# All transposes by DMA, and the output projection at the end of its step, in a two-attention language-model block

## The chip, the cores and the metric

The kernel runs on one core of a Trainium2 chip. The core has five engines, each with its own in-order queue of instructions: TensorE (PE in the profile; PEld is its weight load), VectorE (DVE), ScalarE (ACT), GpSimd (POOL) and SyncE (SP), which here only issues DMAs. They meet through semaphores. The metric is the device time of one execution in microseconds (us), less is better.

## The reference

128 sequences of 128 tokens each go through one block of width 256:

```
h = weight[token_ids]                       # 50257 x 256 table
h = h + attn(layernorm(h))                  # 16 heads of 64, band of 64 keys, biases, Wo
h = h + ffn(layernorm(h))
# ffn: 16 heads of 16, unmasked attention, z @ Wo, l2 norm, z @ Wff, l2 norm, exact gelu
```

Every product that counts is made with operands split into two fp16 parts, hi and lo: hi*hi + hi*lo + lo*hi, three matmuls for one.

## The kernel before

The work goes in groups of T = 4 sequences, 32 groups (NG). It is a software pipeline with an order written out by hand: an iteration `it` has 8 steps, in each step every engine does the jobs that the table AT puts there, for up to four groups at different depths (`SPAN`). `AT["wo"] = 6 + 2t` means that the output projection of sequence t comes 6 + 2t steps after its group's step 0. Steps 0, 2, 4, 6 are even steps, the others odd. All engines run the same steps in the same order, each in its own queue:

- The first attention goes by eight windows w (one sequence, eight heads). In step w TensorE makes the scores once roughly (`for_max`), VectorE reduces them to the negative maximum (`neg_max`, L666), TensorE makes them again in full (`scores`) and adds the maximum, ScalarE exponentiates (L536). GpSimd masks and splits them in the next step (L361 to L375, `e_hi`, `e_lo`); then comes the product with v (`pv`), which VectorE divides by the row sum into `o_f`, TensorE transposes (`o`), and ScalarE and VectorE split into `oT_hi`, `oT_lo`.
- `wo` is the output projection (24 matmuls of 256 columns). VectorE adds the residual to it (`h2`, L616) and does the statistics of the second norm; GpSimd takes the power (L395, L398); ScalarE writes the normed `x2` (L521); TensorE transposes it (`x2T`).
- The second attention: `qk2` projects, its k half is put into zero-padded blocks by 8 small DMAs (`k2p`, L304), `scores2` makes a head's scores with three matmuls, VectorE takes the maximum (L681), ScalarE the exponential (`f`, L501), VectorE the sums (`sums`: L644, L649) and the scaled values `v2n` (L654), TensorE `z`, then `wf`.
- Projections `k`, `q`, `v` of a later group fill each step.

A step has two parts on TensorE: `for_max`, the jobs of FIRST, `scores` and `scores2`; then the jobs of SECOND and the second maximum (`less_max2`). In even steps before:

```
FIRST = [["x2T", "k", "wo"], ...]
SECOND = [["z", "pv", "q", "v", "o"], ...]
```

VectorE's order in an even step is neg_max, x2T_lo, k_lo, the sums up to v2n, the work behind `wo`, the second maximum, then the results of part two. Every TensorE job writes one of four PSUM banks of `ring` in turn, and waits until the job that last used it has been read (`done`). In step 4 GpSimd gathers the residual rows of the next group with four indirect DMAs (L424), after a wait on `done["wo"]` of the fourth sequence of the group before it; the masks of the window of step 4 stand behind them in its queue.

Of the kernel before, what the change touches and what calls it, by code (L numbers as in the profile page):

```python
# [4 lines left out]
F32 = mybir.dt.float32  # L5
# [14 lines left out]
def tower_kernel(nc, tok, table, wq, bq, wk, bk, wv, bv, wo, bo, wq2, wk2, wv2, wo2, wff, out):  # L20
# [28 lines left out]
          "o": [w + 1 for w in range(W)],  # L49
# [11 lines left out]
    FIRST = [["x2T", "k", "wo"], ["qk2", "k", "xT", "wf"]]  # L61
    SECOND = [["z", "pv", "q", "v", "o"], ["v2", "pv", "q", "v", "o"]]
# [16 lines left out]
    STEADY = [job for s in range(STEPS) for part in range(2) for job in jobs(s, SPAN, part)]  # L79
# [3 lines left out]
    def before_on_bank(it, kind, d, n):  # L83

        now = LOOP[0] if not isinstance(it, int) else it
        runs = [(now - i, k, dd, m) for i in (1, 0) for s in range(STEPS) for part in range(2)
                for k, dd, m in jobs(s, live_in(now - i), part)]
        here = runs.index((now, kind, d, n))
        same = [x for x in runs[:here] if BANK[x[1], x[3]] == BANK[kind, n]]
        if not same:  # L90
            return None
        when, k, dd, m = same[-1]
        return k, dd + now - when, m

    ctx = ExitStack()
    with ctx:  # L96
# [24 lines left out]
        rows_1 = sb("rows_1", [1, 2, D], F32)  # L121
# [5 lines left out]
        xn = sb("xn", [P, T, D], F32)  # L127
# [3 lines left out]
        x2 = sb("x2", [P, 2, D], F32)  # L131
# [4 lines left out]
        xT_hi = sb("xT_hi", [P, 2, DC, N], F16)  # L136
        xT_lo = sb("xT_lo", [P, 2, DC, N], F16)
# [33 lines left out]
        c_row, bo_row = rows_1[:, 0], rows_1[:, 1]  # L171
# [10 lines left out]
        st_wff, wo2T, st_wf = [in_lo[:, i * 512:(i + 1) * 512].rearrange("p (c n) -> p c n", c=DC) for i in range(3)]  # L182

# [27 lines left out]
        xn_ok = sem("xn_ok")  # L211
        ln2_st = sem("ln2_st")
# [16 lines left out]
        k2_in = [sem(f"k2_in{b}") for b in range(2)]  # L229
        k2_zero = sem("k2_zero")  # L230
# [37 lines left out]
        def _(sp):  # L268
# [13 lines left out]
            sp.wait_ge(k2_zero, 1)  # L282

            def iteration(it, live):
                for s in range(STEPS):
# [5 lines left out]
                    if s == 2 and 0 in live:  # L291
# [3 lines left out]
                        sp.dma_start(idx2[:], tok[:, bass.ds(it * T, T)]).then_inc(idx2_in, 16)  # L295
                    for d, t in at("qk2", s, live):
# [25 lines left out]
        def _(pool):  # L322
# [29 lines left out]
            nc.gpsimd.memset(k2p[:], 0.0).then_inc(k2_zero, 1)  # L352

            def iteration(it, live):
                for s in range(STEPS):
# [23 lines left out]
                    if s == 0 and -1 in live:  # L379
                        pool.wait_ge(idx_in, count(it, 16, -1, 16))  # L380
                        ge(pool, xn_ok, count(it, T, -1, 0))
# [11 lines left out]
                    for d, t in at("wo", s, live):  # L393
# [48 lines left out]
        def _(act):  # L442
# [13 lines left out]

            def taken(it, kind, d, n):
                act.wait_ge(made[kind], count(it, PER[kind], d, n + 1))
                b = RG[:, BANK[kind, n]]
                if kind == "xT":  # L460
                    nc.scalar.activation(xT_hi[:, (it - d) % 2, :, 2 * n * P:2 * (n + 1) * P].rearrange("p c (t n) -> p t c n", t=2),
                                         b.rearrange("p (t c n) -> p t c n", t=2, c=DC),
                                         ACT.Copy).then_inc(high[kind], 1)
                elif kind == "x2T":
                    nc.scalar.activation(x2T_hi[:].rearrange("p c n -> p (c n)"), b[:, 0:D],
                                         ACT.Copy).then_inc(high[kind], 1)
                elif kind == "z":
# [9 lines left out]
                elif kind == "o":  # L477
                    e, t = n // T, n % T
                    nc.scalar.activation(oT_hi[:, t, e * C4:(e + 1) * C4].rearrange("p c n -> p (c n)"), b,
                                         ACT.Copy).then_inc(high[kind], 1)  # L480
                elif kind == "qk2":
                    ge(act, s2_ps, count(it, W, d, 2 * n - 2))
                    ge(act, k2_in[n % 2], count(it, 2 * 128, d, n // 2 * 128))
                    nc.scalar.activation(qk2[:, n % 2, 0], b, ACT.Copy).then_inc(high[kind], 1)
# [19 lines left out]
            def normed(it, d, t):  # L504

                act.wait_ge(ln1_sh, count(it, 1, d, 1))
                ge(act, made["xT"], count(it, T // 2, d, 0))
                nc.scalar.activation(xn[:, t], rows[:, t], ACT.Identity, scale=rstd[:, 0, t:t + 1],
                                     bias=shift[:, 0, t:t + 1]).then_inc(xn_ok, 1)

            def iteration(it, live):
                for s in range(STEPS):
                    for d, v in before(s, live, "s2"):
                        exp2(it, d, v)
                    for kind, d, n in jobs(s, live, 0):
                        if kind != "wo":
                            taken(it, kind, d, n)
                    for d, t in before(s, live, "wo"):
                        act.wait_ge(ln2_sh, count(it, T, d, t + 1))
                        ge(act, made["x2T"], count(it, T, d, t - 1))  # L520
                        nc.scalar.activation(x2[:, t % 2], h2[:, t], ACT.Identity, scale=rstd[:, 1, t:t + 1],  # L521
                                             bias=shift[:, 1, t:t + 1]).then_inc(x2_ok, 1)
# [26 lines left out]
        def _(dve):  # L549
# [19 lines left out]
            def rest(it, kind, d, n):  # L569

                b = RG[:, BANK[kind, n]]
# [4 lines left out]
                if kind == "xT":  # L576
                    at_n = slice(2 * n * P, 2 * (n + 1) * P)
                    nc.vector.tensor_tensor(xT_lo[:, (it - d) % 2, :, at_n].rearrange("p c (t n) -> p t c n", t=2),
                                            b.rearrange("p (t c n) -> p t c n", t=2, c=DC),
                                            xT_hi[:, (it - d) % 2, :, at_n].rearrange("p c (t n) -> p t c n", t=2),  # L580
                                            ALU.subtract).then_inc(done[kind], 1)
                elif kind in ("x2T", "z"):
                    lo, hi = (x2T_lo, x2T_hi) if kind == "x2T" else (zT_lo, zT_hi)
                    nc.vector.tensor_tensor(lo[:].rearrange("p c n -> p (c n)"), b[:, 0:D],
                                            hi[:].rearrange("p c n -> p (c n)"), ALU.subtract).then_inc(done[kind], 1)
# [332 lines left out]
```

## Time and profile before

| | |
|---|---|
| median of 3 runs | 3139.97 us (3139.48 to 3140.38) |
| the profiled execution | 3140.25 us, of which 3138.5 us lie between its first and last instruction |
| mean granted TensorE clock | 0.990 of full speed |
| busy share | PE 97%, DVE 77%, POOL 60%, ACT 56% |

The busy shares are means over the whole run. A row of a timeline gives the start in us, the duration in us, the engine, line and operation; the start of the next row minus its own start is what the engine's pace costs. A bracket at the end is idle time of the engine and what ended it.

### The profile page before, as it was taken

The page shows a single profiled execution, that of the slowest core. Times are in us where ns is not written, and L with a number is a line of the kernel's source. Part 1 is how long each engine was busy: PE and PEld are TensorE (multiplying, and loading weights), DVE is VectorE, ACT ScalarE, POOL GpSimd, SP SyncE. Part 2 cuts the span into 40 slices and gives each one's busy share as a digit, 9 for nine tenths or more (in the row PEclk, how much of TensorE's full clock was granted, in tenths as well). Part 3 has the DMA queues.
Part 4 walks back from the last instruction along what each step waited for, and adds up shares of the span by engine and source line. Part 5 has one row for each costly group of instructions (what it writes and reads, how often), then busy time and mean ns, then how long its engine had stood idle before and what let it go on. Part 6 is the DMA issues. An engine that isn't in the chain of part 4 may idle for free. (4 is left out here: it accounts for less than half of the span.)

```text
span 3138.5 us, 103877 instructions
## 1 busy us (share of the span) xinstructions
PE 3028.7 (97%) x43982; PEld 2085.8 (66%) x43982; DVE 2404.0 (77%) x4621; ACT 1766.9 (56%) x3212; POOL 1897.2 (60%) x1913
## 2 busy tenths in 40 slices
PE   3999999999999999999999999999999999999985
PEld 1567666666666666666666666666666666666663
DVE  3678777778777778777778777778777777777774
ACT  2455655655655555655655655555555555655643
POOL 2656566666566666566666566666566666566561
PEclk8999999999999999999999999999999999999998
DMA  2001001111001111001111001111001110001000
GB/s 84 15 22 34 21 28 34 35 29 33 22 28 34 35 30 32 22 28 34 35 29 32 21 28 34 36 31 31 22 27 34 35 33 29 22 28 34 29 28 28
DMA packets 98960, 96.27 MB, mean 31 GB/s; under 512 B 33985, under 2 KB 85442, under 8 KB 98498
## 3 DMA queue, kind: packets, MB, share of 16 engines
q1 hardware_dynamic: 86210, 56.06, 5.9%
q0 software_dynamic: 12288, 33.57, 3.7%
q8 instruction: 349, 5.72, 0.8%
q14 instruction: 113, 0.93, 0.1%
HBM read 39.20 MB, written 16.78 MB: 18 GB/s over the span
## 5 line engine op out<-in xcount | busy, mean ns | idle before, releaser
L375 POOL TENSOR_TENSOR e_lo<-e_f,e_hi 128x1024 f16<-128x1024 f32 x256 | 545.2, 2130 | 21.9
L536 ACT ACTIVATE e_f<-scores 128x1024 f32<-128x1024 f32 x256 | 262.0, 1023 | 333.3 <-PE scores L818 308.7
L361 POOL TENSOR_SCALAR_AFFINE_SELECT e_f<-e_f 128x1024 f32<-128x1024 f32 x256 | 281.6, 1100 | 220.0 <-ACT e_f L536 219.4
L472 ACT ACTIVATE q_hi<-ring,bias_qk 128x512 f16<-128x512 f32 x256 | 175.9, 687 | 399.7 <-PE ring L700 399.7
L700 PE MATMUL ring<-xT_hi,w_hi 128*128 128x512 f16 x1024 | 390.4, 381 | 6.9 <-DVE oT_lo L598 5.0
L700 PE MATMUL ring<-xT_lo,w_hi 128*128 128x512 f16 x1024 | 390.1, 381 | 0.0
L700 PE MATMUL ring<-xT_hi,w_lo 128*128 128x512 f16 x1024 | 389.9, 381 | 0.0
L588 DVE SCALAR_TENSOR_TENSOR q_lo<-ring,bias_qk,q_hi 128x512 f16<-128x512 f32 x256 | 191.9, 750 | 204.8 <-ACT q_hi L472 204.7
L681 DVE TENSOR_REDUCE neg_max<-scores 128x8 bf16<-128x1024 f32 x256 | 312.0, 1219 | 22.6 <-PE scores L848 22.1
L588 DVE SCALAR_TENSOR_TENSOR k_lo<-ring,bias_qk,k_hi 128x512 f16<-128x512 f32 x256 | 192.3, 751 | 160.8 <-ACT k_hi L472 160.5
L644 DVE TENSOR_REDUCE sum<-f 128x8 f32<-128x1024 f32 x256 | 309.6, 1209 | 4.6 <-ACT f L501 4.6
L666 DVE TENSOR_REDUCE neg_max<-scores 128x8 bf16<-128x1024 f32 x256 | 310.9, 1215 | 0.5 <-PE scores L810 0.5
L472 ACT ACTIVATE k_hi<-ring,bias_qk 128x512 f16<-128x512 f32 x256 | 175.9, 687 | 214.0 <-PE ring L700 214.0
L372 POOL CAST e_hi<-e_f 128x1024 f16<-128x1024 f32 x256 | 265.3, 1036 | 50.7 <-POOL e_f L366 50.7
L395 POOL TENSOR_TENSOR rstd<-rstd,pow_half 128x1 f32<-128x1 f32 x128 | 71.7, 560 | 344.2 <-DVE rstd L625 344.2
L700 PE MATMUL ring<-wo_hi,oT_hi 128*128 128x256 f16 x1024 | 279.6, 273 | 0.0
L700 PE MATMUL ring<-wo_hi,oT_lo 128*128 128x256 f16 x1024 | 279.6, 273 | 0.0
L700 PE MATMUL ring<-wo_lo,oT_hi 128*128 128x256 f16 x1024 | 279.6, 273 | 0.0
L501 ACT ACTIVATE f<-scores 128x1024 f32<-128x1024 f32 x256 | 263.2, 1028 | 8.7 <-PE scores L856 5.1
L593 DVE TENSOR_TENSOR v_lo<-ring,v_hi 128x512 f16<-128x512 f32 x256 | 177.0, 692 | 105.8 <-ACT v_hi L475 103.0
L475 ACT ACTIVATE v_hi<-ring 128x512 f16<-128x512 f32 x256 | 152.8, 597 | 155.9 <-PE ring L700 155.9
L607 DVE TENSOR_TENSOR o_f<-ring,rsum 128x256 f32<-128x256 f32 x512 | 217.4, 425 | 17.6
(156 smaller groups left out, 9243.8 us busy)
## 6 DMA issues: line engine op xcount, KB each, us to landing
k2p<-qk SPq DMA_DIRECT2D x1024, 16.0 KB, 1.8
h<-h SPq DMA_DIRECT2D x32, 512.0 KB, 3.6
out_dram<-y SPq DMA_DIRECT2D x32, 512.0 KB, 3.0
rows<-in_L_tok_weight_dram,idx POOLq DMA_INDIRECT x128
res<-in_L_tok_weight_dram,idx POOLq DMA_INDIRECT x128
q_hi<-in_L_attn_Wq_dram SPq DMA_DIRECT2D x1, 1024.0 KB
q_lo<-in_L_attn_Wk_dram SPq DMA_DIRECT2D x1, 1024.0 KB
k_hi<-in_L_attn_Wv_dram SPq DMA_DIRECT2D x1, 1024.0 KB
```

The source lines that it names most:

```text
L361: nc.gpsimd.affine_select(out=ef, in_=ef, compare_op=ALU.is_ge, fill=0.0, base=0, pattern=[[0, 2 * C4], [1, P]], channel_multiplier=-1).th ...
L372: nc.gpsimd.tensor_copy(e_hi[:, w % 2].rearrange("p b c n -> p (b c n)"), e_f[:, w % 2].rearrange("p b c n -> p (b c n)")).then_inc(e_h, 1)
L375: nc.gpsimd.tensor_tensor(e_lo[:, w % 2].rearrange("p b c n -> p (b c n)"), e_f[:, w % 2].rearrange("p b c n -> p (b c n)"), e_hi[:, w % 2 ...
L472: nc.scalar.activation(hi[:, n], b, ACT.Identity, bias=bias_qk[:, w, n:n + 1]).then_inc(high[kind], 1)
L501: nc.scalar.activation(f[:, t % 2, c].rearrange("p (b m) n -> p b (m n)", b=2), EF[:], ACT.Exp, scale=SCALE2).then_inc(f_exp, 2)
L536: nc.scalar.activation(e_f[:, w % 2].rearrange("p b c n -> p b (c n)"), AB[:], ACT.Exp, scale=SCALE1).then_inc(e_exp, 1)
L588: nc.vector.scalar_tensor_tensor(out=lo[:, n], in0=b, scalar=bias_qk[:, w, n:n + 1], in1=hi[:, n], op0=ALU.add, op1=ALU.subtract).then_inc ...
L607: nc.vector.tensor_tensor(o_f[:, n % 2], pv[:, :, 0:HD], rsum[:, n % 2].unsqueeze(2).broadcast_to([P, 4, HD]), ALU.mult).then_inc(done[kin ...
L644: nc.vector.tensor_reduce(out=sum2[:, t % 2, c * 8:(c + 1) * 8], in_=f[:, t % 2, c], op=ALU.add, axis=AX.X).then_inc(f_sum, 1)
L666: nc.vector.tensor_reduce(out=neg_max[:, w % 2], in_=AB[:].rearrange("p b (c n) -> p b c n", c=C4), op=ALU.max, axis=AX.X, negate=True).th ...
L681: nc.vector.tensor_reduce(out=neg_max2[:, v % 2], in_=EF[:].rearrange("p b (c n) -> p b c n", c=4), op=ALU.max, axis=AX.X, negate=True).th ...
L700: ins = MM(dst, x, w, start=n == 0, stop=n == 3 * len(a) - 1, skip_group_check=True)
```

## The change

The three kinds of TensorE transposes go (`o`, `x2T`, `xT`), and DMA transposes on SP's queue take their place. The normed inputs and the attention output are split into hi and lo before they are transposed. `pv` is scaled in PSUM where it lies; ScalarE takes the hi part from there, VectorE the lo part. The second attention's q and k are written as stacked columns of 64 for each head (hi, hi, lo, zero against hi, lo, hi, zero) and transposed by one DMA of 128 x 2048, so that `scores2` needs one matmul for a head instead of three; `qk2` is made the other way round, with six matmuls of 512 columns. `x2T`'s lo part goes from VectorE to GpSimd. `wo` goes from part one of even steps to the end of part two, and the GpSimd powers and the ScalarE norm behind it to the next step.

```diff
-          "o": [w + 1 for w in range(W)],
+          "o": [w + 1 for w in range(W) for _ in range(2)],
...
-    FIRST = [["x2T", "k", "wo"], ["qk2", "k", "xT", "wf"]]
-    SECOND = [["z", "pv", "q", "v", "o"], ["v2", "pv", "q", "v", "o"]]
+    FIRST = [["x2T", "k"], ["xT", "qk2", "k", "wf"]]
+    SECOND = [["z", "pv", "o", "q", "v", "wo"], ["v2", "pv", "o", "q", "v"]]
...
+                    for d, n in at("xT", s, live):
+
+                        if n == T // 2 - 1:
+                            b = (it - d) % 2
+                            sp.wait_ge(done["xT"], count(it, T // 2, d, T // 2))
...
+                            for xT, x in ((xT_hi, x_hi), (xT_lo, x_lo)):
+                                sp.dma_start_transpose(xT[:, b].rearrange("p t c n -> p (t c) n"),
+                                                       x[:].rearrange("p t n -> p (t n)")).then_inc(xT_in[b], 16)
+                    for d, t in at("x2T", s, live):
+                        sp.wait_ge(done["x2T"], count(it, T, d, t + 1))
...
+                        sp.dma_start_transpose(x2T_hi[:], x2_hi[:]).then_inc(x2T_in, 16)
+                        sp.dma_start_transpose(x2T_lo[:], x2_lo[:]).then_inc(x2T_in, 16)
                     for d, t in at("qk2", s, live):
...
-                        for j in range(8):
-                            r = slice(j * DH2, (j + 1) * DH2)
-                            sp.dma_start(k2p[r, t % 2, j % 4], qk2[r, t % 2, :, D:2 * D]).then_inc(k2_in[t % 2], 16)
+                        sp.dma_start_transpose(qk2T[:, t % 2].rearrange("p w h n -> p (w h) n"),
+                                               qk2[:, 0:2 * H * HALF]).then_inc(qk2_in[t % 2], 16)
+                    for d, w in before(s, live, "sm"):
+
+                        e, t = w // T, w % T
+                        cs = slice(e * C4, (e + 1) * C4)
+                        sp.wait_ge(done["pv"], count(it, 2 * W, d, 2 * w + 2))
...
+                        sp.dma_start_transpose(oT_hi[:, t, cs], o_hi[:].rearrange("p a g d -> p (a g d)")
+                                               ).then_inc(oT_in[t], 16)
+                        sp.dma_start_transpose(oT_lo[:, t, cs], o_lo[:].rearrange("p a g d -> p (a g d)")
+                                               ).then_inc(oT_in[t], 16)
...
-                    for d, t in at("wo", s, live):
+                    for d, t in at("x2T", s, live):
+
+                        pool.wait_ge(high["x2T"], count(it, T, d, t + 1))
+                        nc.gpsimd.tensor_tensor(x2_lo[:], x2[:], x2_hi[:], ALU.subtract).then_inc(done["x2T"], 1)
+                    for d, t in before(s, live, "wo"):
...
-                    nc.scalar.activation(qk2[:, n % 2, 0], b, ACT.Copy).then_inc(high[kind], 1)
...
+                    nc.scalar.activation(qk2_highs[:, 0], b[:, 0:D].rearrange("p (h c) -> p h c", c=DH2).unsqueeze(
+                        2).broadcast_to([P, H, 2, DH2]), ACT.Copy)
+                    nc.scalar.activation(qk2_highs[:, 1], b[:, D:2 * D].rearrange("p (h c) -> p h c", c=DH2).unsqueeze(
+                        2).broadcast_to([P, H, 2, DH2]), ACT.Copy).then_inc(high[kind], 1)
...
                     for kind, d, n in jobs(s, live, 1):
-                        if kind != "pv":
+                        if kind not in ("pv", "wo"):
                             taken(it, kind, d, n)
+                    for d, t in before(s, live, "wo"):
+                        act.wait_ge(ln2_sh, count(it, T, d, t + 1))
+                        ge(act, done["x2T"], count(it, T, d, t))
+                        nc.scalar.activation(x2[:], h2[:, t], ACT.Identity, scale=rstd[:, 1, t:t + 1],
+                                             bias=shift[:, 1, t:t + 1]).then_inc(x2_ok, 1)
...
-                    nc.vector.tensor_tensor(o_f[:, n % 2], pv[:, :, 0:HD],
+                    nc.vector.tensor_tensor(pv[:, :, 0:HD], pv[:, :, 0:HD],
                                             rsum[:, n % 2].unsqueeze(2).broadcast_to([P, 4, HD]),
-                                            ALU.mult).then_inc(done[kind], 1)
+                                            ALU.mult).then_inc(o_f, 1)
...
                     for d, v in before(s, live, "s2"):
                         sums(it, d, v)
-                    for kind, d, n in jobs(s, live, 0):
-                        if kind == "wo":
-                            rest(it, kind, d, n)
...
-                    for n, (x, z) in enumerate(SPLIT):
-                        for b in range(2):
-                            r = slice(b * HALF, (b + 1) * HALF)
-                            ins = MM(EF[:, b, m * P:(m + 1) * P], k2p[r, t % 2, m, x, at_c], qk2[r, t % 2, z, at_c],
-                                     start=m == 0 and n == 0, stop=False, skip_group_check=True)
+                    for b in range(2):
+                        r = slice(b * HALF, (b + 1) * HALF)
+                        ins = MM(EF[:, b, m * P:(m + 1) * P], qk2T[r, t % 2, 1, 4 * c + m], qk2T[r, t % 2, 0, 4 * c + m],
+                                 start=m == 0, stop=False, skip_group_check=True)
```

The gather of step 4 and its wait on `done["wo"]` are not touched.

## Rows read from the trace of the kernel before

**Rows 1.** The page's busy times: us, share of the span, instructions.

```profile
PE 3028.7 (97%) x43982; PEld 2085.8 (66%) x43982; DVE 2404.0 (77%) x4621; ACT 1766.9 (56%) x3212; POOL 1897.2 (60%) x1913
```

**Rows 2.** The waits: who for whom, us in total, times, longest.

```profile
PE ring L787 <- DVE v2n L654: 4.0, 3, 3.3
```

**Rows 3.** Busy time by stretch: steps 4, 5 and 1, then a whole iteration.

```profile
1503.12:1514.95 11.83, 11.83 (x185) 8.47 (x184) 9.86 (x22) 9.23 (x15) 6.66 (x8) 1.00 0.06 16
1514.95:1526.35 11.40, 11.36 (x161) 7.49 (x160) 8.07 (x13) 6.86 (x15) 10.63 (x8) 1.00 0.25 74
1561.40:1572.80 11.40, 11.35 (x162) 7.47 (x160) 9.82 (x23) 6.97 (x16) 4.51 (x5) 1.00 0.07 15
...
1503.12:1596.20 93.08, 92.83 (x1373) 64.42 (x1373) 74.20 (x144) 54.04 (x99) 58.37 (x59) 1.00 0.11 30
```

**Rows 4.** TensorE's timeline, an even step (step 4) and pv of step 5.

```profile
1503.12 0.39 PE L805 MATMUL scores<-ident_h,band 64*128 64x256 bf16 x4
...
1503.66 0.44 PE L772 MATMUL ring<-ident,x 128*128 128x128 f32 x2
...
1505.23 0.27 PE L700 MATMUL ring<-wo_hi,oT_hi 128*128 128x256 f16 x1
...
1507.95 0.29 PE L818 MATMUL scores<-ident_b,neg_max 64*128 64x64 bf16 x8
...
1508.75 0.83 PE L848 MATMUL scores<-qk,k2p 64*128 64x128 f16 x24
1509.42 0.28 PE L818 MATMUL scores<-ident_b,neg_max 64*128 64x64 bf16 x8
1509.63 1.08 PE L787 MATMUL ring<-f,v2n 128*32 128x128 f32 x32
...
1511.39 0.38 PE L700 MATMUL ring<-xT_hi,w_hi 128*128 128x512 f16 x1
...
1513.98 0.60 PE L764 MATMUL ring<-ident,o_f 128*128 128x128 f32 x4
1514.42 0.60 PE L856 MATMUL scores<-neg_max,ident_b 128*128 128x512 bf16 x2
...
1522.08 0.19 PE L700 MATMUL ring<-v_hi,e_hi 128*128 128x66 f16 x1
```

**Rows 5.** VectorE's timeline, the same even step.

```profile
1503.59 0.68 DVE L598 TENSOR_TENSOR oT_lo<-ring,oT_hi 128x512 f16<-128x512 f32 x1
1504.19 1.22 DVE L666 TENSOR_REDUCE neg_max<-scores 128x8 bf16<-128x1024 f32 x1
...
1506.15 0.75 DVE L588 SCALAR_TENSOR_TENSOR k_lo<-ring,bias_qk,k_hi 128x512 f16<-128x512 f32 x1 [0.42 <-ACT k_hi L472]
...
1508.35 0.49 DVE L654 TENSOR_TENSOR v2n<-v,rsum 128x128 f32<-128x128 f32 x2
1508.76 0.42 DVE L616 SCALAR_TENSOR_TENSOR h<-ring,res 128x256 f32<-128x256 f32 x1
...
1510.07 0.14 DVE L625 TENSOR_SCALAR rstd<-mv 128x1 f32<-128x1 f32 x1
```

**Rows 6.** GpSimd's timeline, steps 4 and 5.

```profile
1511.70 1.12 POOL L424 DMA_INDIRECT res<-in_L_tok_weight_dram,idx  x1 [0.59 <-issue]
...
1516.60 1.11 POOL L361 TENSOR_SCALAR_AFFINE_SELECT e_f<-e_f 128x1024 f32<-128x1024 f32 x1
...
1519.85 2.13 POOL L375 TENSOR_TENSOR e_lo<-e_f,e_hi 128x1024 f16<-128x1024 f32 x1
```

**Rows 7.** Busy time by stretch near the end of the run: clock is third from right.

```profile
3106.00:3108.00 2.00, 0.00 (x0) 0.00 (x0) 1.77 (x4) 0.12 (x1) 0.00 (x0) 1.00 0.11 26
...
3110.00:3112.00 2.00, 2.00 (x33) 1.35 (x30) 1.18 (x1) 0.16 (x1) 0.00 (x0) 0.50 0.00 0
```

**Rows 8.** SP's queue: its DMAs (KB each, us to landing) on the page.

```profile
k2p<-qk SPq DMA_DIRECT2D x1024, 16.0 KB, 1.8
h<-h SPq DMA_DIRECT2D x32, 512.0 KB, 3.6
```

**Rows 9.** SP's queue: eight `k2p` issues of one sequence, in the timeline.

```profile
1518.52 5.03 SPq L304 DMA_DIRECT2D k2p<-qk  x8
```

More of the change, by code:

```diff
@@ L77, in live_in, with banked @@
         return [d for d in SPAN if 0 <= it - d < NG]
-    STEADY = [job for s in range(STEPS) for part in range(2) for job in jobs(s, SPAN, part)]
+    TURNED = ("xT", "x2T", "o")
+    def banked(s, live, part):
+        return [job for job in jobs(s, live, part) if job[0] not in TURNED]
+    STEADY = [job for s in range(STEPS) for part in range(2) for job in banked(s, SPAN, part)]
     BANK = {(kind, n): p % 4 for p, (kind, _, n) in enumerate(STEADY)}
@@ L86, in before_on_bank @@
         runs = [(now - i, k, dd, m) for i in (1, 0) for s in range(STEPS) for part in range(2)
-                for k, dd, m in jobs(s, live_in(now - i), part)]
+                for k, dd, m in banked(s, live_in(now - i), part)]
         here = runs.index((now, kind, d, n))
@@ L211, in tower_kernel @@
         xn_ok = sem("xn_ok")
+        xT_in = [sem(f"xT_in{b}") for b in range(2)]
+        x2T_in = sem("x2T_in")
+        oT_in = [sem(f"oT_in{t}") for t in range(T)]
         ln2_st = sem("ln2_st")
@@ L228, in tower_kernel @@
         o_r = sem("o_r")
-        k2_in = [sem(f"k2_in{b}") for b in range(2)]
-        k2_zero = sem("k2_zero")
+        o_f = sem("o_f")
+        qk2_in = [sem(f"qk2_in{b}") for b in range(2)]
+        qk2_zero = sem("qk2_zero")
         s2_ps = sem("s2_ps")
@@ L237, in tower_kernel @@
         v2n_ok = sem("v2n_ok")
-        made = {kind: sem(f"made_{kind}") for kind in AT if kind not in ("sm", "s2")}
+        made = {kind: sem(f"made_{kind}") for kind in AT if kind not in ("sm", "s2") + TURNED}
         high = {kind: sem(f"high_{kind}") for kind in ("x2T", "qk2", "k", "q", "v", "o", "z", "xT")}
-        done = {kind: sem(f"done_{kind}") for kind in made}
+        done = {kind: sem(f"done_{kind}") for kind in AT if kind not in ("sm", "s2", "o")}
         ss_ok = sem("ss_ok")
@@ L506, in normed @@
                 act.wait_ge(ln1_sh, count(it, 1, d, 1))
-                ge(act, made["xT"], count(it, T // 2, d, 0))
-                nc.scalar.activation(xn[:, t], rows[:, t], ACT.Identity, scale=rstd[:, 0, t:t + 1],
+                nc.scalar.activation(rows[:, t], rows[:, t], ACT.Identity, scale=rstd[:, 0, t:t + 1],
                                      bias=shift[:, 0, t:t + 1]).then_inc(xn_ok, 1)
@@ L515, in iteration @@
                     for kind, d, n in jobs(s, live, 0):
[L516 to L522, printed above, removed]
+                        taken(it, kind, d, n)
                     if s == 2 and -1 in live:
@@ L668, in iteration @@
                     for kind, d, n in jobs(s, live, 0):
[L669 removed]
+                        if kind in ("qk2", "k", "xT"):
                             rest(it, kind, d, n)
```

155 lines of the change are left out of this document (79 added, 76 removed).

## The prediction

> **What bounds the kernel now.** I read the page first. TensorE is busy for 97% of the span, no other engine for more than 77% [rows 1]. That is a mean, so the steps come next. In the middle of the run an iteration of 8 steps takes 93.08 us, TensorE is busy for 92.83 of them, and an even step takes 11.8 us, an odd one some 11.4 [rows 3]. The waits agree: over the whole run TensorE waited 4.0 us for `v2n` ahead of `z` [rows 2]. So the kernel is bound by TensorE's own work, and what is taken from that queue is gained, as long as the others deliver in time.
>
> How much time they have is seen only in the timelines. In the even step that starts at T = 1503.12 (the start of `for_max`), TensorE comes to `z` at T+6.51 [rows 4]. VectorE ends `v2n`, which `z` needs, at 1508.84, T+5.72 [rows 5]. From T+1.07 on VectorE worked without a break but for 0.42 us, in which it waited for `k_hi`. TensorE is ahead of a stall by 0.8 us, no more. And in step 5 `pv` starts at 1522.08, 0.1 us after GpSimd ended `e_lo` at 1521.98 [rows 4, 6]: there is no slack at all there. Two chains run level with TensorE already.
>
> **What the change takes from TensorE.** `o`: 0.44 us (1513.98 to 1514.42), eight in an iteration, 3.5 us. `x2T`: what lies between 1503.66 and 1505.23 less one `k` of 1.30 (`q` and `v` together take 2.59), so 0.28, four times, 1.1. `xT`: 8 transposes at `o`'s 0.11, 0.9. `scores2`: 0.67 (1508.75 to 1509.42) for 24 matmuls, a third of it for 8, so 0.45 saved eight times, 3.6 [rows 4]. `qk2` streams as many columns as before; I put it at nothing. Together 9.1 of 93.1 us. If TensorE stayed the bound, the iteration would be 84.0.
>
> **What it does to the even steps.** With `wo` (1505.23 to 1507.95, 2.7 us with its gap) and `x2T` gone from part one and `scores2` shorter, the work between `for_max` and `z` shrinks by 3.4 us. VectorE's chain under it does not shrink. `neg_max` starts at about T+1.0: `oT_lo` no longer stands ahead of it, but neither do the transposes ahead of `for_max`. It ends at T+2.2. TensorE has done `for_max` (0.54) and `k` (1.30) at T+1.84 and waits 0.4 us. Scores 0.80, `scores2` 0.22, the maximum 0.21 bring it to T+3.45. VectorE begins `k_lo` at T+2.8 instead of T+3.03, since `k` comes 0.28 us earlier; ScalarE can't do much better, as the norm that made `x2` now ends its odd step. From there to the end of `v2n` it is 2.69 us [rows 5], so `z` starts at T+5.6, after a wait of 2.1 us. The remainder is `z` and `pv` 1.76, `q` and `v` 2.59, `wo` 2.7, the second maximum 0.53 [rows 4]: the step ends at T+13.2 instead of T+11.83. Four of them cost 1.3 each: +5.3 us. The bounds: `k_lo` half a microsecond earlier if ScalarE is free, or as late as before; 2 us less or 1 more in an iteration.
>
> **Odd steps.** They lose `o` and part of `scores2`, 0.9 us each, and step 3 also `xT`: -4.5 us. At their start VectorE now has the work behind `wo` (1508.76 to 1510.21, 1.45 us [rows 5]) ahead of `neg_max`, but there TensorE has `qk2`, `k` and `wf`, 3.9 us at `k`'s 1.3 each, to do meanwhile. Without that cover it would cost 1.4 each. In step 1, where VectorE does the first norm too, the cover is not enough: its 9.82 busy us [rows 3], less 0.60 for `oT_lo`, plus twice 0.34 for the two halves that replace it, plus 1.45, are 11.4, against 10.5 of TensorE: +0.9 us.
>
> **Step 5.** GpSimd's gather in step 4 waits for the fourth `wo`, and the masks of that window stand behind it in the queue. `wo` now ends with step 4, 0.53 us before T of step 5; with `h2`'s 0.42 the wait ends at T-0.1. Issue gap and gathers are 0.59 and 4.90 us (1511.70 to 1516.60), the masks and splits 5.4 (to 1521.98) [rows 6]. With the 0.1 us that `pv` followed `e_lo` before, it starts at T+10.9 and not at T+6.7; with 0.7 for `pv`, 2.6 for `q` and `v` and 0.53 the step ends at T+14.7, where 10.5 would have done: +4.2 us. The GpSimd powers that move behind the masks are late by nothing that counts: `x2` is wanted at the end of ScalarE's odd step.
>
> **ScalarE, VectorE and GpSimd otherwise.** The second `qk2` activation, the hi parts of 256 columns, `x2_lo` on GpSimd: these engines have 23 to 40% idle [rows 1], and the places where that idle time doesn't help are those above. I put the rest at nothing, at most 1 us in an iteration.
>
> **The DMA transposes.** The trace shows none. An iteration has 30 of them, 2 for `xT`, 8 for `x2T`, 4 for `qk2`, 16 for `o`: 160 blocks of 128 x 128. From below, each costs what an ordinary DMA does: an issue of 0.63 us (5.03 for eight [rows 9]), 19 us of the queue, and 1.8 us to landing for 16 KB, 3.6 for 512 KB [rows 8]. From above, each block costs one such issue: 101 us of the queue, more than the iteration. The nearest row is `h<-h`, 512 KB within SBUF in one instruction, so I take the lower end. Then all are in time: `qk2`'s lo part is done at about T+4.1 of an odd step, the transpose lands at T+8.3, `scores2` wants it at T+13.5; `xT` lands at T+8.2 of step 3, `k` wants it at T+11; `o` has a step.
>
> **The clock.** The waits in step 5 are 4.2 us long. Near the end of the run, TensorE stood still at 3106 to 3108, and from 3110 to 3112 the granted clock was 0.50, the lower of its two levels, 1.2 GHz [rows 7]. If that happens at each step 5, the 3.3 us of `pv`, `q` and `v` take up to 2 us more; from below, nothing. I take 1 us.
>
> **The sum.** +5.3 - 4.5 + 0.9 + 4.2 + 1 = +6.9 us in an iteration. The 32 groups make some 31 full iterations (the first and last ones lack one attention or the other): +214 us. The profiled execution took 3140.25 us, 0.3 above the median of the runs, and the span lies 1.75 below it: 3355 us. With the bounds above (4 to 9 us in an iteration) the likeliest case spans 3265 to 3420.
>
> **Rivals.**
>
> *SP's queue is the bound.* At 0.63 us for a block, `qk2`'s 16 blocks are issued by T+14.2 and land at T+16, 2.5 us late; the wait for `v2n` hides 2.1 of that. In step 3 `xT`'s 16 blocks stand ahead of it, 10 us, and it is 12.5 late, 10 after that cover. Together some 11 us in an iteration on top of 5.9: 17 x 31 = +530, 3670 us. It begins to count at about 0.4 us for a block. Against it: one instruction moves 512 KB in 3.6 us. For it: a transpose may be split into blocks by its issuer. The Trainium skill, VectorE: DVE Perf Modes, section "The three transpose paths", gives 1309 ns for a 128 x 128 block through the DMA crossbar and 390 ns through TensorE; no run here shows it. By that price, one block after the other, an iteration would have 209 us of transposes, and the run, as an estimate from the page, some 6,700 us.
>
> *TensorE stays the bound, and the change is faster.* The wait ahead of `z` fails to appear because VectorE's chain moves up with TensorE: if the chain was only paced by TensorE's order, `z` follows as `k` and `for_max` come sooner. Then 31 x 9.1 = 282 us are gained, 2858 us. For it: VectorE is busy for 77% only, and its waits are mostly for ScalarE and TensorE. Against it: between `neg_max` and `v2n` only 0.42 of 4.65 us was a wait [rows 5]. It is faster than before as soon as all new waits together stay under 9.1 us in an iteration; I count 15.0 without the clock.
>
> *Between the two:* part of the waits, no change that can be told.
>
> **The chances.** Likeliest case 66%, SP's queue 17%, faster 13%, between 4%. So slower by over 0.2% has 84%, within 0.2% 3%, faster 13%; 0.2%, 6 us, is about what a measurement of this kernel can tell from no change. For 8 in 10 the range is 3200 to 3740: it takes in the likeliest case and most of the queue's.
>
> **What would show it.** Right: even steps of 13 us with a wait for `v2n` of about 2 us ahead of `z` and a short one for `neg_max` ahead of the scores; step 5 of about 15 us, with `pv` waiting for `e_lo`; TensorE's busy time near 84 us in an iteration; gathers that start just after the end of step 4. Wrong: even steps of 11 us or less; TensorE waiting for DMA transposes; SP's queue busy throughout; a granted clock of 0.5 over longer stretches than the start of `pv` in step 5.

## The result and the profile after

The changed kernel takes 3568.07 us (median of 4 runs, 3560.66 to 3587.75), the kernel before 3140.06: ratio 1.1373, 95% interval 1.1327 to 1.1419. The direction was forecast, the size was not: +214 us expected, +428 measured.

The page's busy times of the changed kernel, against [rows 1]:

```profile
PE 2945.5 (83%) x36046; PEld 1812.1 (51%) x36046; DVE 2459.3 (69%) x4749; ACT 1897.5 (53%) x3596; POOL 1977.2 (55%) x2041
```

The waits of TensorE (who for whom, us in total, times, longest), against [rows 2]:

```profile
PE ring L831 <- DVE v2n L717: 302.1, 127, 3.4
PE ring L760 <- issue: 151.5, 35, 6.4
PE scores L862 <- DVE neg_max L729: 62.1, 122, 1.7
...
PE ring L760 <- DMA x2T_lo<-x_lo: 8.9, 10, 3.4
PE scores L890 <- DMA qk2T<-qk: 5.8, 4, 1.6
```

TensorE is busy for less time, 2945.5 us, but 14 points less of the span. Three waits fill the difference: `z` for `v2n` (4.0 us before, 302.1 now, 2.4 each time), `pv` (L760 "issue", 4.5 us in most steps 5 and 4.7 in the mean), the scores for `neg_max`. For the DMA transposes it waits 14.7 us in the whole run, and once, at the start, 20.9 for the first `xT`. All three places are those of the prediction.

The stretches of one iteration (length, busy PE, PEld, DVE, ACT, POOL, clock, DMA share, GB/s): steps 4, 5, 6, 0, 2 and the iteration from step 3 to the next step 3, against [rows 3]:

```profile
1706.76:1721.17 14.41, 12.16 (x162) 8.44 (x162) 9.56 (x18) 10.17 (x17) 4.60 (x5) 0.88 0.21 44
1721.17:1737.85 16.68, 12.16 (x124) 6.59 (x124) 8.56 (x17) 7.00 (x15) 14.32 (x13) 0.90 0.39 88
1737.85:1751.53 13.68, 10.85 (x161) 7.30 (x161) 10.13 (x18) 6.01 (x11) 10.37 (x9) 1.00 0.40 116
...
1761.86:1774.98 13.12, 10.87 (x163) 7.32 (x162) 9.56 (x18) 6.01 (x11) 9.72 (x10) 1.00 0.30 71
...
1785.30:1801.89 16.59, 12.47 (x162) 8.15 (x162) 11.93 (x21) 9.14 (x17) 10.34 (x9) 0.90 0.24 43
1696.42:1801.89 105.47, 89.50 (x1130) 55.50 (x1130) 76.30 (x149) 58.86 (x112) 61.54 (x63) 0.95 0.36 71
```

Where the clock is 1.00 these even steps take 13.1 to 13.7 us, as forecast (13.2). Where it is 0.88 or 0.90 the same work takes longer: TensorE's busy time is 12.16 in step 4 against 10.87 in step 0, which does the same jobs.

The row of [rows 3] that is called a whole iteration ends at 1596.20, before the next step 4 begins. From step 4 to step 4 the kernel before takes 93.89 us, with 93.64 of TensorE's work:

```profile
1597.01 0.39 PE L805 MATMUL scores<-ident_h,band 64*128 64x256 bf16 x4
```

```profile
1503.12:1597.01 93.89, 93.64 (x1377) 64.79 (x1377) 74.56 (x145) 54.80 (x101) 59.01 (x60) 1.00 0.10 30
```

So the forecast saving of 9.1 us leaves 84.5 us of work, not 84.0. The changed iteration above has 89.5; most of the 5.0 between them are matmuls at the lower clock.

TensorE's timeline of that step 4 and of step 5, with T = 1706.76 and 1721.17:

```profile
1706.76 0.39 PE L849 MATMUL scores<-ident_h,band 64*128 64x256 bf16 x4
...
1708.93 0.29 PE L862 MATMUL scores<-ident_b,neg_max 64*128 64x64 bf16 x8 [0.16 <-DVE neg_max L729]
...
1712.37 1.93 PE L831 MATMUL ring<-f,v2n 128*32 128x128 f32 x32 [2.09 <-DVE v2n L717]
...
1732.43 0.21 PE L760 MATMUL ring<-v_hi,e_hi 128*128 128x66 f16 x1 [4.51 <-issue]
```

`z` starts at T+5.61 after 2.09 us (forecast T+5.6 after 2.1), `pv` of step 5 at T+11.26 (forecast T+10.9). But `z` takes 1.93 us instead of 1.08 [rows 4]. The windows that begin at these two starts show why:

```profile
1712.30:1714.30 2.00, 1.93 (x34) 1.58 (x35) 1.06 (x1) 1.97 (x3) 0.00 (x0) 0.50 0.21 41
1732.40:1734.40 2.00, 1.97 (x26) 1.60 (x27) 1.04 (x4) 0.38 (x1) 1.92 (x3) 0.50 0.02 4
```

The granted clock is 0.50, the lower level, behind both waits, the one of 2.1 us too. GpSimd's timeline in step 5, against [rows 6]:

```profile
1722.08 1.12 POOL L477 DMA_INDIRECT res<-in_L_tok_weight_dram,idx  x1 [10.27 <-issue]
...
1726.97 1.10 POOL L410 TENSOR_SCALAR_AFFINE_SELECT e_f<-e_f 128x1024 f32<-128x1024 f32 x1
...
1730.21 2.12 POOL L424 TENSOR_TENSOR e_lo<-e_f,e_hi 128x1024 f16<-128x1024 f32 x1
```

The gather starts 0.9 us after the end of step 4 (the forecast's figures make it 0.5), the masks follow it, and `pv` follows `e_lo` (1732.33) by 0.1 us. And the DMA view (DMAs with the median us to landing, then the queue's packets, MB and share), against [rows 8]:

```profile
oT_lo<-o_lo SPq DMA_TRANSPOSE x256, 2.5
x2T_lo<-x_lo SPq DMA_TRANSPOSE x128, 2.4
qk2T<-qk SPq DMA_TRANSPOSE x128, 4.9
xT_lo<-x_lo SPq DMA_TRANSPOSE x32, 3.6
...
q1 hardware_dynamic: 723138, 207.11, 29.4%
```

They land within the forecast 1.8 to 3.6 us but for `qk2T` (4.9), and nearly all have more time than that: by the waits above, `x2T` came late ten times in the run and `qk2T` four times.

The mean of each step over 24 iterations in the middle of the run (from the start of one `for_max` to the next) gives the account by steps. The last two columns are the run with idle matmuls, below:

| step | before, us | changed, us | clock, changed | idle matmuls, us | their clock |
|---|---|---|---|---|---|
| 0 | 12.22 | 13.69 | 0.955 | 13.02 | 1.000 |
| 1 | 11.48 | 10.53 | 1.000 | 10.61 | 1.000 |
| 2 | 11.83 | 16.63 | 0.888 | 14.90 | 1.000 |
| 3 | 12.09 | 10.33 | 1.000 | 10.33 | 1.000 |
| 4 | 11.83 | 13.94 | 0.945 | 13.48 | 1.000 |
| 5 | 11.65 | 17.06 | 0.862 | 15.23 | 1.000 |
| 6 | 11.82 | 14.79 | 0.922 | 15.90 | 0.954 |
| 7 | 11.22 | 10.33 | 1.000 | 10.34 | 1.000 |
| sum | 94.1 | 107.3 | | 103.8 | |

13.2 us in an iteration, by 31, are 408 of the 430 us between the two profiled executions; the rest lies at the start and the end of the run.

### The profile page after: what moved, and what is told of

It reads as the page before. It is cut to its first block and busy times, and to the rows that moved or that the text cites. A ratio compares the mean times of both kernels' runs of the same rounds, so it can differ in the third digit from the quotient of the medians.

```text
span 3569.0 us, 89545 instructions
## 1 busy us (share of the span) xinstructions
PE 2945.5 (83%) x36046; PEld 1812.1 (51%) x36046; DVE 2459.3 (69%) x4749; ACT 1897.5 (53%) x3596; POOL 1977.2 (55%) x2041
## 3 DMA queue, kind: packets, MB, share of 16 engines
q1 hardware_dynamic: 723138, 207.11, 29.4%
## 5 line engine op out<-in xcount | busy, mean ns | idle before, releaser
L527 ACT ACTIVATE o_hi<-ring 128x256 f16<-128x256 f32 x512 | 196.6, 384 | 471.2 <-DVE ring L670 471.1
L760 PE MATMUL ring<-xT_hi,w_hi 128*128 128x512 f16 x1024 | 422.8, 413 | 24.6 <-DMA xT_lo<-x_lo 20.9
L831 PE MATMUL ring<-f,v2n 128*32 128x128 f32 x4096 | 190.4, 343 | 302.1 <-DVE v2n L717 302.1
L760 PE MATMUL ring<-xT_lo,w_hi 128*128 128x512 f16 x1024 | 418.5, 409 | 0.0
L760 PE MATMUL ring<-xT_hi,w_lo 128*128 128x512 f16 x1024 | 412.3, 403 | 0.0
L760 PE MATMUL ring<-v_hi,e_hi 128*128 128x66 f16 x2048 | 267.7, 212 | 151.7 <-issue 151.5
L760 PEld LDWEIGHTS ring<-v_hi,e_hi 128*128 128x128 f16 x2048 | 217.8, 109 | 197.7 <-issue 196.5
L477 POOL DMA_INDIRECT res<-in_L_tok_weight_dram,idx x128 | 126.8, 991 | 339.8 <-issue 339.8
L831 PEld LDWEIGHTS ring<-f,v2n 128*32 128x32 f32 x4096 | 146.6, 135 | 314.9 <-issue 314.7
L760 PE MATMUL ring<-wo_hi,oT_hi 128*128 128x256 f16 x1024 | 283.7, 277 | 3.4 <-DVE o_lo L661 3.4
L760 PE MATMUL ring<-wo_lo,oT_hi 128*128 128x256 f16 x1024 | 283.4, 277 | 0.0
L760 PE MATMUL ring<-wo_hi,oT_lo 128*128 128x256 f16 x1024 | 283.2, 277 | 0.0
```

Source lines behind the costliest of these rows:

```text
L527: nc.scalar.activation(o_hi[:, g], RG[:, BANK["pv", n], 0:4 * VW].rearrange("p (g d) -> p g d", d=VW)[:, :, 0:HD], ACT.Copy).then_inc(high ...
L760: ins = MM(dst, x, w, start=n == 0, stop=n == 3 * len(a) - 1, skip_group_check=True)
L831: ins = MM(b[2 * DH2 * a:2 * DH2 * (a + 1), c * P:(c + 1) * P], v2n[:, n % 2, 8 * c + 2 * a + e].rearrange("p e d -> p (e d)"), f[:, n % 2 ...
```

## Experiments

Theory A: the waits that `wo`'s new place makes, and the slow clock behind them, are the loss; the DMA transposes are free. Theory B: the DMA transposes make it. Theory C: as A, but with the clock as small as forecast.

**One word moved.** `wo` from the end of an even step to a place ahead of `z`.

```diff
-    SECOND = [["z", "pv", "o", "q", "v", "wo"], ["v2", "pv", "o", "q", "v"]]
+    SECOND = [["wo", "z", "pv", "o", "q", "v"], ["v2", "pv", "o", "q", "v"]]
```

> The changed kernel with one word moved: `wo` stands at the head of an even step's second part, ahead of `z`, and no longer at its end. Theory A (the loss comes from the waits that `wo`'s new place makes, ahead of `z` and, through the gather, in step 5, and from TensorE's clock, which falls behind them; the DMA transposes cost nothing): `wo`'s 2.6 us fill the wait for `v2n`, so even steps take about 11.1 us, step 5 about 10.6, step 2 about 12, the granted clock is 1.00 throughout; an iteration takes about 87 us in place of 107.2, the run about 2930 us, less than either kernel. Theory C (the same waits, but the clock costs only the 1 us of the forecast; the rest of the loss is elsewhere): 14 us less in an iteration, about 3130 us. Theory B (the DMA transposes, by their load or their latency, make the loss): the output's transposes are now wanted some 6 us earlier, so TensorE waits for them; 3450 us or more.

3083.35 us, ratio to before 0.9823 (0.9801 to 0.9845): 485 us less than the changed kernel, with every transpose still a DMA. B is out as the main cause. Step 0 takes 11.06, step 4 10.83, as A says. But steps 1, 2, 5 and 6 take 12.7, 12.4, 11.4 and 12.5. TensorE's waits in steps 1 and 2 of one iteration:

```profile
1538.39 0.38 PE L760 MATMUL ring<-w_hi,x2T_hi 128*128 128x512 f16 x1 [1.83 <-DMA x2T_lo<-x_lo]
...
1551.69 0.29 PE L862 MATMUL scores<-ident_b,neg_max 64*128 64x64 bf16 x8 [1.51 <-DVE neg_max L729]
```

GpSimd's `x2_lo` in the step 0 before, for whose DMA step 1 waits:

```profile
1532.84 0.94 POOL L433 DMA_INDIRECT rows<-in_L_tok_weight_dram,idx  x1 [0.30 <-issue]
1533.81 0.68 POOL L445 TENSOR_TENSOR x_lo<-x,x_hi 128x256 f16<-128x256 f32 x1
```

And step 6 on VectorE, then on GpSimd:

```profile
1598.37 2.63 DVE L717 TENSOR_TENSOR v2n<-v,rsum 128x128 f32<-128x128 f32 x2
```

```profile
1598.05 2.13 POOL L424 TENSOR_TENSOR e_lo<-e_f,e_hi 128x1024 f16<-128x1024 f32 x1
1600.14 0.71 POOL L445 TENSOR_TENSOR x_lo<-x,x_hi 128x256 f16<-128x256 f32 x1
```

The 150 us that A was off are mostly small delays that the long waits had hidden: `x2_lo` stands behind step 0's gather; VectorE carries the first norm out of step 1 into step 2; and in step 6 the two `v2n` instructions, 0.49 us elsewhere [rows 5], take 2.63 and end as GpSimd's `e_lo` and `x2_lo` have ended.

**The move alone, on the kernel before.** All transposes on TensorE, only `wo` and the work behind it moved.

```diff
-    FIRST = [["x2T", "k", "wo"], ["qk2", "k", "xT", "wf"]]
-    SECOND = [["z", "pv", "q", "v", "o"], ["v2", "pv", "q", "v", "o"]]
+    FIRST = [["x2T", "k"], ["qk2", "k", "xT", "wf"]]
+    SECOND = [["z", "pv", "q", "v", "wo", "o"], ["v2", "pv", "q", "v", "o"]]
...
```

> The kernel before, with its transposes on TensorE, and of the change only the new place of `wo` (behind `v`, ahead of `o`), with the second norm's GpSimd and ScalarE work moved with it. Theory A: `z` starts at T+5.8 after a wait of some 2 us, even steps take 13.8 us (+2.0 each), step 5 about 15 (+3.7), and the clock falls behind both waits (+4): some +16 us in an iteration, about 3630 us, no faster than the changed kernel. Theory C: +12 us in an iteration, about 3510 us, clock at 1.00 but for step 5. Theory B: no DMA transpose is in it, so about 3140 us, within 1%.

3762.22 us, ratio 1.1979 (1.1956 to 1.2003): without one DMA transpose it is slower than the whole change. Step 4 and step 5 of one iteration:

```profile
1908.31 1.08 PE L783 MATMUL ring<-f,v2n 128*32 128x128 f32 x32 [1.92 <-DVE v2n L653]
1927.30 0.21 PE L696 MATMUL ring<-v_hi,e_hi 128*128 128x66 f16 x1 [3.74 <-issue]
```

The same two waits. Step 5 has a clock of 0.89 in the mean, steps 0 and 2 0.91: more than C allows. A was 130 us short here. Where the clock stays at 1.00 the even steps take 14.2 to 15.0 us in the mean, not 13.8, and the clock takes some 6 us of an iteration, not 4.

**`wo` back in part one,** the fourth corner.

```diff
-    FIRST = [["x2T", "k"], ["xT", "qk2", "k", "wf"]]
-    SECOND = [["z", "pv", "o", "q", "v", "wo"], ["v2", "pv", "o", "q", "v"]]
+    FIRST = [["x2T", "k", "wo"], ["xT", "qk2", "k", "wf"]]
+    SECOND = [["z", "pv", "o", "q", "v"], ["v2", "pv", "o", "q", "v"]]
...
```

> The changed kernel with `wo` back in an even step's first part, behind `k`, where it stood before, and with VectorE's share of it behind `v2n`; the transposes stay DMAs. With the kernel before, the changed one and the one that moved `wo` alone this makes a table of two by two. Theory A: as with `wo` ahead of `z`, even steps of about 11 us; only in step 6 the `wo` of the fifth window's output can come too early, as its transposes are issued at the end of step 5 and land some 5 us later: about 1 us in an iteration; 3050 to 3120 us. Theory B: TensorE waits for the output's transposes in every even step; 3300 us or more.

3041.20 us, ratio 0.9688 (0.9672 to 0.9705), just under A's range. Step 6 waits for the output's transposes, as both theories allow there, and no other even step does, as B would have it:

```profile
1571.96 0.27 PE L764 MATMUL ring<-wo_hi,oT_hi 128*128 128x256 f16 x1 [0.78 <-DMA oT_lo<-o_lo]
```

The longer wait for a transpose is in step 1: 2.4 us of every iteration for `x2T`, 78.7 us in the run. `x2_lo` stands behind GpSimd's gather here too, and the run on the order on GpSimd, below, takes this wait away.

So the four corners are, in us:

| | `wo` in part one | `wo` at the step's end |
|---|---|---|
| TensorE transposes | 3140 | 3762 |
| DMA transposes | 3041 | 3568 |

The DMA part gains 99 or 194 us, the move costs 622 or 527. "The DMA part" is all of the change but the move: the transposes and the shorter `scores2` that they allow were not taken apart. And the lower left corner differs from the kernel before in one thing more, as the second norm's GpSimd and ScalarE work stays in the step after `wo`.

**The gather set free.** Two buffers for the residual rows in the changed kernel, so that the gather waits for no `wo` of its own iteration.

```diff
-                        ge(pool, done["wo"], count(it, T, 0, 0))
+                        ge(pool, done["wo"], count(it, T, 0, -T))
...
```

> The changed kernel with two buffers for the residual rows, so that the gather of step 4 no longer waits for the `wo` at the end of that step (the unused squares are stored as bf16 to make room). Theory A: step 5 falls from 17.06 us to about 10.5, as its wait of 4.5 us goes and the slow clock behind it too: -6.5 us in an iteration, about 3365 us. Theory C: only the wait goes, -4.5 us, about 3430 us. Theory B: the gather is not what is late; within 1% of the changed kernel.

3367.30 us (3356.08 to 3374.10), 201 less, A's number and not C's. Step 5 of one iteration:

```profile
1721.48:1731.81 10.33, 10.33 (x123) 5.89 (x123) 8.35 (x17) 6.99 (x15) 9.37 (x8) 1.00 0.40 78
```

17.06 has become 10.33 us. Of the 6.7 us 4.7 were the wait, in the mean of 24 iterations; the other 2.0 are what the next run gives for the slow clock behind it (17.06 against 15.1 us).

**Idle matmuls** that keep TensorE busy while it would wait.

```diff
+                    if w == T:
+                        if g == 0:
+                            for i in range(18):
+                                MM(b, wf_hi[:, 0, 0:P], wf_hi[:, 0], start=True, stop=True, skip_group_check=True)
                     if g == 0:
                         pe.wait_ge(e_l, count(it, W, d, w + 1))
...
+                    for i in range(7):
+                        MM(b, wf_hi[:, 0, 0:P], wf_hi[:, 0], start=True, stop=True, skip_group_check=True)
                     pe.wait_ge(v2n_ok, count(it, T, d, n + 1))
```

> The changed kernel with idle matmuls of 512 columns that TensorE does ahead of its two long waits, into the bank that is overwritten next: 7 ahead of `z` (1.5 us), 18 ahead of step 5's `pv` (3.9 us). The waits for `v2n` and `e_lo` still end when they ended. Theory A: the granted clock stays at 1.00, even steps take 13.1 to 13.7 us, step 2 about 14.4, step 5 about 14.7: some -6 us in an iteration, about 3380 us, with more work on TensorE. Theory C: the clock is worth 1 us in an iteration, so about 3540 us, and whatever delays the steps beyond 13.2 and 14.7 us stays. Theory B: no change, 3570 us.

3446.46 us (3441.30 to 3460.17): 122 less, from work that is thrown away. Steps 2, 5 and 6 of one iteration:

```profile
1725.01:1739.89 14.88, 12.47 (x169) 7.90 (x169) 11.81 (x21) 9.00 (x17) 10.31 (x9) 1.00 0.23 46
...
1763.69:1778.78 15.09, 14.51 (x141) 7.58 (x141) 8.39 (x17) 6.98 (x15) 12.72 (x12) 1.00 0.41 88
1778.78:1795.62 16.84, 14.13 (x170) 8.58 (x169) 11.74 (x18) 6.12 (x11) 11.96 (x10) 0.90 0.37 103
```

Steps 0, 2, 4 and 5 keep the full clock and come within 0.6 us of A's lengths (table above); C is out. The 66 us that A was off lie for the most part in step 6, 2.2 us above A's 13.7: its `v2n` pair took 2.66 us beside `e_lo` in this iteration, `z` came at T+7.69, and the clock fell after all.

**The output turned twice.**

```diff
+                        for i, x in enumerate((o_hi, o_lo)):
+                            sp.dma_start_transpose(again[:, i], x[:].rearrange("p a g d -> p (a g d)")
+                                                   ).then_inc(oT_in[t], 16)
...
```

> The changed kernel with each of the output's DMA transposes issued a second time, into a buffer that nobody reads; TensorE and ScalarE wait for all four. The transposes of an iteration rise from 30 to 46, SP's queue by some 19 us in an iteration. Theory A (the DMA transposes cost nothing, the waits of `wo`'s new place and the clock behind them cost all): within 15 us of the changed kernel's 3568. Theory B (their load or latency costs): the output's are half of the transposed bytes; if the 13 us an iteration come from the load, some +6 us in an iteration, 3750 us.

3647.87 us (3639.10 to 3649.58): 80 more than the changed kernel, which neither theory had. The load is not it: steps 3, 5 and 7 take 10.34, 16.95 and 10.33 us as in the changed kernel, and steps 0, 4 and 6 differ from it in both directions with their clock. Step 1 is longer, 13.16 in place of 10.53, and step 2 by 0.75 at a clock of 0.813. (The output's transposes are 64 of the 160 blocks, not half, so B's figure was a little high.) SP's queue in step 0 (T = 2010.81), and then in the changed kernel's step 0 (T = 1761.86):

```profile
2012.30 1.27 SPq L356 DMA_TRANSPOSE again<-o_hi  x1
2013.61 1.27 SPq L356 DMA_TRANSPOSE again<-o_lo  x1
2015.01 0.50 SPq L311 DMA_DIRECT2D idx<-in_x_dram  x1
```

```profile
1763.43 0.50 SPq L310 DMA_DIRECT2D idx<-in_x_dram  x1
```

TensorE in step 1:

```profile
2026.90 0.38 PE L764 MATMUL ring<-w_hi,x2T_hi 128*128 128x512 f16 x1 [2.37 <-DMA x2T_lo<-x_lo]
```

The small `idx` read stands behind the transposes; the gather needs it, `x2_lo` stands behind the gather on GpSimd, and `x2T` behind that. In the changed kernel `idx` was issued at T+1.6, here at T+4.2. TensorE's waits for `x2T` rise from 8.9 to 81.4 us in the run, which is most of the 80. A transpose holds SP's queue for 1.2 us, and that is its price where something urgent follows.

**Order on GpSimd.** `wo` ahead of `z`, two residual buffers, `x2_lo` ahead of step 0's gather.

> `wo` ahead of `z`, the two buffers for the residual rows, and on GpSimd `x2_lo` ahead of step 0's gather. Theory A (what kept the first of these from 2930 us are late GpSimd instructions: `x2_lo` behind the gather, 1.8 us in step 1; the masks behind the gather, 0.7 in step 5; `v2n` beside `e_lo` and `x2_lo`, 1.5 in step 6): about 87 us in an iteration, 2955 us. Rival (those steps are long because VectorE and ScalarE have too much to do there): steps 1, 5 and 6 stay at 12.7, 11.4 and 12.5 us, 3060 to 3080 us.

2946.83 us, ratio 0.9385 (0.9370 to 0.9401), as A says. Steps 1 and 5 are 10.34 and 10.33 us, step 6 11.59; steps 1 and 6 of one iteration:

```profile
1468.81:1479.14 10.33, 10.33 (x123) 5.89 (x122) 8.66 (x22) 5.76 (x14) 5.14 (x7) 1.00 0.41 76
1523.53:1535.07 11.54, 10.96 (x161) 7.24 (x161) 9.96 (x21) 5.50 (x11) 10.45 (x11) 1.00 0.42 126
```

**The first norm in two halves,** on top of that: the first gather in step 7, two of the four statistics in step 0.

```diff
...
+                    if s == 0 and -1 in live:
+                        first_stats(it, (0, 1))
```

> The kernel of the run before this one, and the first gather in step 7 instead of step 0, with half of the first norm's statistics on VectorE at the end of step 0. Theory A (step 2's scores wait 1.5 us for `neg_max` because VectorE does the whole first norm in step 1): step 2 falls from 12.4 to about 11.1, 85.7 us in an iteration, about 2915 us. Rival (step 2 is long for its own work): no change to the run before this one, about 2955 us.

2932.32 us, ratio 0.9342 (0.9326 to 0.9357). Step 2 falls from 12.41 to 11.77, half of what A said. TensorE's wait for `neg_max` there falls from 1.51 to 0.87 us: the norm is a cause, and the 0.87 that is left has another, which stays open.

**Masks behind `v2n`,** first on the changed kernel.

```diff
+                    for d, t in before(s, live, "z"):
+                        pool.wait_ge(v2n_ok, count(it, T, d, t + 1))
...
                     for d, w in before(s, live, "sm"):
```

> The changed kernel with one more wait: GpSimd begins an odd step's masks only when the `v2n` of the even step before it is done. Theory A2 (a term that the forecast lacked: beside GpSimd's work on `e_f` VectorE's `v2n` pair takes 1.3 us in place of 0.49, mostly in steps 2 and 6, and `z` waits for it): `v2n` comes about 0.85 us earlier in step 2 and in step 6, 1.5 us in an iteration, about 3520 us, less if the clock falls less often for the shorter waits. Rival (`v2n` is slow for its own reasons, such as where its operands lie): still 1.3 us, and the masks are only later; 3570 us or a little more.

3495.78 us (3489.93 to 3506.92): an added wait gains 72 us, where A2 had 48. In the changed kernel the `v2n` pair runs beside the masks alone 34 times and takes 1.34 us in the mean; here once, at 0.69. The pair in step 2:

```profile
1754.55 0.49 DVE L720 TENSOR_TENSOR v2n<-v,rsum 128x128 f32<-128x128 f32 x2
```

In step 2 the wait ahead of `z` falls from 2.62 to 1.73 us, as A2 says. In step 6 the pair now mostly meets `e_lo` and `x2_lo` and still takes 0.91 in the mean (1.18 before); the wait there falls only from 2.77 to 2.51. Steps 2 and 6 as a whole fall by 0.84 and 0.97 us, so step 6's gain is for the most part the clock, which differs from step to step in both directions (0.975 in place of 0.922 in step 6, 0.90 in place of 0.945 in step 4).

The same wait on top of the norm in halves:

> The fastest kernel so far (norm in halves) with the same wait of GpSimd. Theory A2: its `v2n` pairs take 1.3 to 1.5 us in two to three steps of an iteration; at 0.49 VectorE gets up to 2.5 us of an iteration back, of which TensorE's path sees only what it waits for VectorE in steps 2 and 6, about 0.6 us each: 2895 to 2932 us. Rival: no change, 2932 us.

2912.97 us, ratio 0.9281 (0.9268 to 0.9294), within A2's range and the fastest. One iteration:

```profile
1440.43:1526.85 86.42, 84.91 (x1129) 52.43 (x1129) 74.19 (x148) 57.88 (x113) 61.53 (x63) 1.00 0.47 87
```

TensorE is the bound again, with 84.9 us of work where the kernel before had 93.64.

## Why the prediction was right in direction and wrong in size

- **What TensorE saves**, 9.1 us: right, from a row that was read wrongly. The iteration before has 93.64 us of TensorE's work and not 92.83, so 84.5 were to be left; the fastest kernel, at full clock, has 84.9.
- **Even steps**, +1.3 each: right. In steps 0 and 4 `z` starts within 0.1 us of the forecast; at full clock steps 0, 4 and 6 take 13.1, 13.5 and 13.8 us in the mean against 13.2.
- **Odd steps**, -0.9 and step 3 -1.8: right (-0.95, -0.89, -1.76).
- **Step 5**, +4.2 against 10.5: nearly right at full clock, 15.1 against 14.7.
- **Step 1's first norm**, +0.9: too small. It comes out in step 2. With idle matmuls step 2 takes 14.90, +3.1 against before, where 1.3 and 0.9 were forecast. The scores wait 1.5 us there for `neg_max`:

```profile
1788.83 0.29 PE L862 MATMUL scores<-ident_b,neg_max 64*128 64x64 bf16 x8 [1.50 <-DVE neg_max L729]
```

- **The clock**, "I take 1 us", bounds 0 to 2: this is the term that failed. Worked out: at full clock the changed kernel's steps would be 13.1, 10.5, 14.9, 10.3, 13.5, 15.1, 13.8 and 10.3 us (steps 2 and 5 from the idle matmuls, the others from windows at 1.00), together 101.5; they are 107.3. So the clock costs 5.8 us in an iteration, 4.8 more than forecast; by 31 that is some 150 of the 214 us that are missing. The steps at full clock are 1.5 us longer in sum than forecast, mostly steps 2 and 6 with the norm and `v2n`: some 45 us more. About 20 lie at the start and the end of the run.

  The prediction counted the clock for step 5 alone, because its row showed a fall after a longer standstill [rows 7]. Step 5's share is 2.0 us. The bound of 2 has no row behind it: 3.3 us of work at half the clock would be 3.3 more. What was left out are the even steps: the clock falls behind the wait ahead of `z` as well, in step 2 in all of the 24 iterations and in steps 0, 4 and 6 in 9 to 11 of them, and where it falls these steps take 1.0 to 2.5 us more in the mean.

  The trace of the kernel before had a row that could have told. In one step 5 TensorE waited for 1.80 us, and the clock was 0.50 right behind it; in another it waited for 1.82 us, and the clock stayed (two timeline rows, then the window behind each):

```profile
2650.88 0.19 PE L700 MATMUL ring<-v_hi,e_hi 128*128 128x66 f16 x1 [1.80 <-issue]
...
1334.29 0.19 PE L700 MATMUL ring<-v_hi,e_hi 128*128 128x66 f16 x1 [1.82 <-issue]
```

```profile
2651.50:2653.50 2.00, 2.00 (x14) 0.90 (x12) 1.08 (x4) 0.00 (x0) 2.00 (x2) 0.50 0.00 1
...
1334.30:1336.30 2.00, 2.00 (x30) 1.30 (x31) 1.12 (x4) 0.00 (x0) 2.00 (x1) 1.00 0.03 8
```

- **A term that was missing**: `v2n` beside GpSimd. The chain up to `v2n` was counted at its 2.69 us of before [rows 5]. The moves shifted the masks against it, and 0.49 became 1.4 us in step 2 and 1.0 to 1.8 in step 6. VectorE in step 4, then in step 2:

```profile
1711.73 0.49 DVE L717 TENSOR_TENSOR v2n<-v,rsum 128x128 f32<-128x128 f32 x2
...
1791.26 1.38 DVE L717 TENSOR_TENSOR v2n<-v,rsum 128x128 f32<-128x128 f32 x2
```

And GpSimd in step 2:

```profile
1791.41 1.09 POOL L410 TENSOR_SCALAR_AFFINE_SELECT e_f<-e_f 128x1024 f32<-128x1024 f32 x1 [0.24 <-ACT e_f L599]
```

- **SP's queue as the bound**: did not happen, though its time was read too low. The 30 transposes of an iteration hold the queue for 42.5 us in the mean, where the lower end taken was 19 and the upper 101. The hold goes by the instruction more than by the block: 1.2 us for two blocks (`x2T`) as for four (`oT`), 1.3 for eight (`xT`), 1.8 to 3.3 for sixteen (`qk2T`). That is under 0.25 a block where it mattered, in `xT` and `qk2T`; the 0.4 from which it was to count is itself too high, since with `xT`'s 16 blocks ahead of `qk2`'s 16 in step 3 the forecast's own times leave 0.3. The Trainium skill, VectorE: DVE Perf Modes, section "The three transpose paths", has 1309 ns for one block; here four land in 2.4 to 2.5 us, so its price can't be multiplied by the blocks, and the measurement decides. Its 390 ns through TensorE does have a row here: four of `o`'s transposes take 0.44 us of TensorE's time, 0.11 each [rows 4].
- **Two readings**: "23 to 40% idle" leaves out ScalarE, which [rows 1] has 44% idle, and the window of step 1 in [rows 3] starts 0.23 us early (9.97 us of VectorE's work in the step, not 9.82). Neither moves the sum by more than 0.2 us.
- **TensorE stays the bound**: did not happen, since VectorE's chain did not move up. It is what happens as soon as `wo` covers that chain again.

## What to carry to other kernels

Work that sits ahead of a wait is cover; before moving it, read what the wait's chain needs, and who is queued behind the semaphore that the moved work raises. Count a standstill of TensorE twice: the time itself, and the slow matmuls behind it; here 2.1 us of waiting cost 1.0 to 1.5 more where the clock fell (steps 4 and 0), and 4.7 us cost 2.0 more (step 5). A change with a good and a bad part is split into a table of two by two first: here it held a gain of 99 us and a loss of over 500.

## What was not expected of the hardware

- The clock follows a pattern that repeats for several iterations and then changes: step 6 of the changed kernel took 16.3, 16.7 and 14.4 us in three iterations (clock 0.79, 0.80 and 1.00), 13.6 or 13.7 in the four that followed, at 1.00, then 16.4 at 0.79. What sets the pattern stays open.
- VectorE's two-operand instruction on SBUF stands still beside some of GpSimd's. The `v2n` pair takes 0.49 us alone, 1.34 in the mean beside a mask, 2.66 beside `e_lo` with `x2_lo` behind it, and in the rows above it ends 0.14 or 0.15 us after the mask or after `x2_lo`. `k_lo`, which has one operand in PSUM, takes 0.75 beside `e_lo` in all of 91 cases of the changed kernel. The Trainium skill, SBUF — State Buffer, section "Who interferes with whom", says that a VectorE instruction with two SBUF inputs contends with a GpSimd instruction that reads SBUF, and that their shared port pair is an exclusive lock; the traces agree, and so does the gain of the added wait, 72 us.
- The DMA engines' load from SP's queue, 29.4%, went up to 39.3% with half as many transposes again, without a step that is longer for the load; what shows is the 1.2 us for which a transpose holds that queue.
